# A six-stage Perceiver block on one core: key chunks, joined norms, load order, filler matmuls and fp32r bias rows

**Trace summary.** The page is one execution under the profiler, slowest core; times in us unless marked ns, Lnnn a source line. Parts: engine busy times, 40 slices in busy tenths (PEclk is TensorE's granted clock), DMA queues, the critical chain, the costliest instruction groups (busy, mean ns, idle before and its releaser), DMA issues.

```text
span 487.1 us, 8361 instructions
## 1 busy us (share of the span) xinstructions
PE 415.5 (85%) x3276; PEld 319.0 (65%) x3276; DVE 341.8 (70%) x870; ACT 193.6 (40%) x406; POOL 64.4 (13%) x88
## 2 busy tenths in 40 slices
PE   0998899999999997431878987899999897999996
PEld 0897788888898887210433442566666554699995
DVE  5496899977667622689972235888995687876764
ACT  3464723513523101112400112887885043256761
POOL 4128068590000000000010000000000100000000
PEclk9999999999999999555957999999999998999999
DMA  8990200000000200997061589514203200009910
GB/s 270 353 256 2 87 1 1 1 1 0 2 0 1 86 1 21 384 377 254 1 210 49 182 280 357 213 50 131 89 3 98 77 1 1 0 8 339 306 41 24
DMA packets 37177, 55.55 MB, mean 114 GB/s; under 512 B 1016, under 2 KB 31240, under 8 KB 37136
## 3 DMA queue, kind: packets, MB, share of 16 engines
q1 hardware_dynamic: 37136, 54.99, 33.6%
HBM read 54.72 MB, written 0.26 MB: 113 GB/s over the span
## 4 chain that ended last, share of the span: by engine, by line
PE 66%; DVE 21%; issue 8%; ACT 3%; POOL 1%; DMA 1%; POOLq 0%; DVEq 0%
PE bank L1676 11%; PE scores L1639 9%; PE scores L2186 6%; PE scores L1998 4%; PE bank L2032 3%; PE scores L1658 3%; PE scores L2204 2%; PE bank L2014 2%; PE bank L2204 2%; PE scores L1571 2%; PE scores L2014 2%; PE scores L1928 2%; PE bank L1692 1%; PE scores L1888 1%; PE bank L1678 1%
## 5 line engine op out<-in xcount | busy, mean ns | idle before, releaser
L660 ACT ACTIVATE sb_prob<-scores,sb_nmax 128x1024 f32<-128x1024 f32 x16 | 17.8, 1113 | 56.3 <-DVE sb_nmax L970 56.2
L1639 PE MATMUL scores<-sb_cols_hi,sb_qs 128*128 128x512 f32 x128 | 38.7, 404 | 1.1 <-ACT sb_prob L662 1.1
L522 POOL TENSOR_TENSOR sb_rstd<-sb_var,sb_half 128x2 f32<-128x2 f32 x8 | 5.6, 704 | 242.5 <-DVE sb_var L864 242.4
L1534 PE MATMUL scores<-sb_identb 128*128 128x512 bf16 x88 | 21.8, 403 | 12.7 <-DVE sb_pt L1214 12.7
L964 DVE TENSOR_REDUCE sb_mx<-scores 128x1 f32<-128x1024 f32 x16 | 19.6, 1223 | 15.8 <-PE scores L1644 15.7
L1676 PE MATMUL bank<-sb_pt,sb_ctx 128*128 128x256 f32 x128 | 29.0, 379 | 0.0
L1639 PEld LDWEIGHTS scores<-sb_cols_hi,sb_qs 128*128 128x128 f32 x128 | 22.9, 188 | 6.4 <-ACT sb_prob L662 1.3
L1676 PEld LDWEIGHTS bank<-sb_pt,sb_ctx 128*128 128x128 f32 x128 | 23.7, 190 | 2.9
L1534 PEld LDWEIGHTS scores<-sb_identb 128*128 128x128 bf16 x88 | 8.9, 104 | 25.4 <-issue 17.2
L821 ACT ACTIVATE sb_arena_q<-scores,sb_cols 128x128 f32<-128x128 f32 x64 | 21.6, 373 | 6.1 <-PE scores L2186 4.9
L1998 PE MATMUL scores<-sb_xnt,sb_arena_q 32*128 32x512 f32 x128 | 18.2, 639 | 3.4 <-DVE sb_mxd L1323 2.9
(11 more groups left out here) (510 smaller groups left out, 1176.7 us busy)
## 6 DMA issues: line engine op xcount, KB each, us to landing
sb_ctx<-in_ctx SPq DMA_DIRECT2D x6, 1024.0 KB, 7.4
sb_xnt<-in_ctxt SPq DMA_DIRECT2D x8, 512.0 KB, 4.1
sb_ring<-in_w1b SPq DMA_DIRECT2D x4, 1024.0 KB, 8.0
sb_ring<-in_w2b SPq DMA_DIRECT2D x4, 1024.0 KB, 9.9
sb_wA<-in_w1b SPq DMA_DIRECT2D x4, 1024.0 KB, 5.1
sb_wA<-in_w2b SPq DMA_DIRECT2D x4, 1024.0 KB, 8.3
sb_ring<-in_w2a SPq DMA_DIRECT2D x3, 1024.0 KB, 7.5
sb_ring<-in_w1a SPq DMA_DIRECT2D x2, 1024.0 KB, 7.2
```

The lines of the kernel that those rows point to most:

```text
L1534: mm(bank, identb[:, :], identb[:, :].unsqueeze(1).broadcast_to([P, 4, P]), start=True, stop=True)
L1639: mm(bk(j), qs[k % 2][:, part, c, :], columns[:, c, j * 512:(j + 1) * 512], start=n == 0, stop=n == 3 * KC - 1)
```

**Old kernel.**

| what | value |
|---|---|
| median of three runs | 489.38 us (489.19 to 493.21) |
| profiled execution, its own time | 488.86 us |
| its span | 487.1 us |
| busy: TensorE, VectorE, ScalarE, GpSimd | 415.5, 341.8, 193.6, 64.4 us |
| granted TensorE clock, mean of the span | 0.939 |
| 60 to 100 us: TensorE, VectorE busy | 40.00, 37.23 of 40 us |
| 100 to 134 us: TensorE, VectorE busy | 34.00, 24.90 of 34 us |
| granted clock at 194-206, 206-218, 218-230, 230-250 us | 0.58, 0.50, 0.50, 0.76 |
| mean of the 8 instructions of the global maxima (L1785, 128 columns, fp32) | 501 ns |
| mean of a transpose of the same shape in the attention (L1658) | 273 ns |
| eight filler matmuls (L1534) from 257.32 us on | 3.59 us |

**Task.**

```python
x = x + xattn0(ctx, _layernorm(x))   # normalises its latents once more: ln = _layernorm(_layernorm(x))
x = x + int_attn(_layernorm(x))      # int8 fake-quantised, integer softmax, four per-tensor maxima
x = x + experts0(_layernorm(x))      # its own norm again; 8 experts, 32 rows each, biases b1, b2
x = x + xattn1(...); x = x + spectral_attn(...); x = x + experts1(...)

# xattn0: B=4, 64 latents, 1024 context rows, 8 heads of 128, width 256
xn, ln = _layernorm(ctx), _layernorm(latents)
q = ln @ Wq + bq
k, v = split(concat([xn, ln]) @ Wkv + bkv)     # 1024 + 64 = 1088 keys
out = softmax(q k^T / sqrt(128)) v @ Wo + bo
```

**Modification.** Five parts. The first attention splits the 1088 keys into three chunks of 384, 384 and 320 columns, one to a bank, all in three fp32r passes; 64 columns of the third bank are filled once with a large negative number, so that one maximum and one exponential cover all three banks. Where two norms follow one another (start, experts), both come from one set of statistics: `var` and `var * (1 + eps) + eps * eps` go through one power on GpSimd. The query weights load ahead of the first context block; TensorE runs 17 filler matmuls at the start, ScalarE an early exponential, and two of the context preparations move in between the folded queries. Filler matmuls are set around the waits of the integer attention and ahead of the experts. Bias rows of the first experts become fp32r in two parts, high and low, on 40 partitions (GpSimd makes them during the first attention), and their matmuls move behind the transposes of x.

```diff
+KEY_BANKS, CHUNK = 3, 384
+BIAS_ROWS = 32 + E
+WARM = 17
@@ loads @@
+            sp.dma_start(wq0, wq0_in.rearrange("(k p) n -> p k n", p=P)).then_inc(sem["wq0"], 16)
             load_ctx(0)
-            sp.dma_start(wq0, wq0_in.rearrange("(k p) n -> p k n", p=P)).then_inc(sem["wq0"], 16)
@@ GpSimd @@
-                pool.tensor_copy(xnt[:, b % 2, :, S:S0], lnt[:, :, b * N:(b + 1) * N]).then_inc(sem["latcols"], 1)
+                latents, hi = lnt[:, :, b * N:(b + 1) * N], cols_hi[:, b % 2, :, S:S0]
+                link(pool.tensor_copy(hi, latents))
+                pool.tensor_tensor(cols_lo[:, lo_place[b], :, S:S0], latents, hi.bitcast(F32), ALU.subtract).then_inc(sem["latcols"], 1)
...
+            def bias_tables():
...
+                link(pool.tensor_copy(bias_rows[32:BIAS_ROWS, :], erows[32:BIAS_ROWS, 0:F + C]))
+                pool.tensor_tensor(bias_rows[32:BIAS_ROWS, :], erows[32:BIAS_ROWS, 0:F + C],
+                                   bias_rows[32:BIAS_ROWS, :].bitcast(F32), ALU.subtract).then_inc(sem["consts"], 1)
@@ ScalarE @@
+            act.activation(tiny[:, 14:15], ones[:, 0:1], ACT.Exp)
...
-                act.activation(prob[:, k % 2, 0:S].rearrange("p (j n) -> p j n", j=2), scores[:, 0:2, :], ACT.Exp,
-                               bias=nmax[:, k:k + 1], accum_out=sums[:, k, 0:1])
-                act.activation(prob[:, k % 2, S:S0], scores[:, 2, 0:N], ACT.Exp,
-                               bias=nmax[:, k:k + 1], accum_out=sums[:, k, 1:2]).then_inc(sem["exp_done"], 1)
+                act.activation(prob[:, k % 2, :].rearrange("p (j n) -> p j n", j=KEY_BANKS), scores[:, 0:KEY_BANKS, 0:CHUNK], ACT.Exp,
+                               bias=nmax[:, k:k + 1], accum_out=sums[:, k, 0:1]).then_inc(sem["exp_done"], 1)
@@ VectorE @@
+            def double_norm(src, meanwhile=None):
+
+                v.bn_stats(stats[:, 0, :], src[:, 0, :])
+                link(v.bn_stats(stats[:, 1, :], src[:, 1, :]))
+                v.bn_aggr(mv[:, 0, :], stats[:, 0, :])
+                link(v.bn_aggr(mv[:, 1, :], stats[:, 1, :]))
+                v.tensor_scalar(var[:, 0:T], mv[:, 0:T, 1], EPS, None, ALU.add)
+                v.tensor_scalar(var[:, T:2 * T], mv[:, 0:T, 1], 1.0 + EPS, EPS * EPS, ALU.mult, ALU.add).then_inc(sem["var_ready"], 1)
...
+            def normed(dst, src, lo):
+
+                for t in range(T):
+                    ins = v.tensor_scalar(dst[:, t, :], src[:, t, :], mv[:, t, 0:1], rstd[:, lo + t:lo + t + 1], ALU.subtract, ALU.mult)
+                return ins
@@ start @@
-            layer_norm(x, xl, None, softplus_inputs)
-            layer_norm(xl, xa, "lat")
+            double_norm(x, softplus_inputs)
+            normed(xa, x, T).then_inc(sem["double_norm"], 1)
@@ max_a @@
-                v.tensor_reduce(mx2[:, k, 0:1], scores[:, 0:2, :], XY, ALU.max)
-                link(v.tensor_reduce(mx2[:, k, 1:2], scores[:, 2, 0:N], X, ALU.max))
...
-                link(v.tensor_reduce(nmax[:, k:k + 1], mx2[:, k, :], X, ALU.max, negate=True))
+                link(v.tensor_reduce(nmax[:, k:k + 1], scores[:, 0:KEY_BANKS, 0:CHUNK], XY, ALU.max, negate=True))
@@ experts @@
-            layer_norm(x, xl, None)
-            layer_norm(xl, xa, "norm_out")
+            double_norm(x)
+            normed(xa, x, T).then_inc(sem["norm_out"], 1)
+            normed(xl, x, 0).then_inc(sem["double_norm"], 1)
@@ TensorE, start @@
+            filler = ones[:, :].bitcast(BF16)
+            for _ in range(WARM):
+                mm(bk(7), filler[:, 0:P], filler[:, 0:P].unsqueeze(1).broadcast_to([P, 4, P]), start=True, stop=True)
...
-            for f in range(4):
-                prep(0, f)
             pe.wait_ge(sem["wkt0"], 16)
             for h in range(H0):
+                if h == 4:
+                    prep(0, 0)
+                    prep(0, 1)
...
+            prep(0, 2)
+            prep(0, 3)
@@ scores_a @@
-                for j in range(2):
-                    if r == 0:
+                if k == 0:
+                    mm(bk(2)[:, S0 - 2 * CHUNK:CHUNK], identb[:, :], masked_b[:, :], start=True, stop=True)
+                for j in range(KEY_BANKS):
+                    part = slice(j * CHUNK, min((j + 1) * CHUNK, S0))
...
-                        part, columns = passes[a]
-                        mm(bk(j), qs[k % 2][:, part, c, :], columns[:, c, j * 512:(j + 1) * 512], start=n == 0, stop=n == 3 * KC - 1)
...
-                for c in range(KC):
-                    ins = mm(bk(2)[:, 0:N], qf[:, c, b, 2 * r:2 * r + 2, :].rearrange("p h n -> p (h n)"), xnt[:, b % 2, c, S:S0],
-                             start=c == 0, stop=c == KC - 1)
+                        q, columns = passes[a]
+                        ins = mm(bk(j)[:, 0:part.stop - part.start], qs[k % 2][:, q, c, :], columns[:, c, part],
+                                 start=n == 0, stop=n == 3 * KC - 1, skip_group_check=j == 2)
@@ integer attention, TensorE @@
+            keep_clock(bk(0), 20)
             global_max()
+            keep_clock(bk(0), 7)
             pe.wait_ge(sem["norm_out"], 1)
...
+            keep_clock(bk(0), 2)
             pe.wait_ge(sem["xT"], 1)
...
+            keep_clock(bk(6), 12)
             global_max()
+            keep_clock(bk(6), 12)
...
+            keep_clock(bk(4), 2)
             pe.wait_ge(sem["kbd_done"], 2)
...
+            keep_clock(bk(4), 13)
             global_max()
...
+            keep_clock(bk(4), 13)
             global_max()
+            keep_clock(bk(4), 8)
             pe.wait_ge(sem["ob_done"], 1)
@@ experts, TensorE @@
+            keep_clock(bk(7), 23)
...
-            hidden_bias(0, 0)
-            hidden_bias(0, 1)
-            output_bias(0)
-            output_bias(1)
-            pe.wait_ge(sem["x_done"], 4)
-            hidden_bias(1, 0)
-            hidden_bias(1, 1)
-            keep_clock(bk(7), 8)
-            turn_x(xa, 2)
+            turn_x(xa, 2, hidden_biases)      # after the transposes: 3 of the 4 hidden biases
...
             ins.then_inc(sem["xa_psum"], 1)
+            hidden_bias(1, 1)
+            output_bias(0)
+            output_bias(1)
```

More of the change, by code:

```diff
@@ L119, in perceiver @@
         causal_b = sb("causal_b", [P, N], BF16)
-        expert_rows = sb("expert_rows", [E, 2, P])
+        expert_rows = sb("expert_rows", [BIAS_ROWS, 2, P])
+        expert_low = sb("expert_low", [BIAS_ROWS, 2, P])
+        expert_pick = sb("expert_pick", [BIAS_ROWS, 2, P], F32R)
+        bias_rows = sb("bias_rows", [BIAS_ROWS, F + C], F32R)
         earlier = sb("earlier", [P, E, E])
         half = sb("half", [P, KT])
+        masked_b = sb("masked_b", [P, KEY_BANKS * CHUNK - S0], BF16)
         integer_consts = sb("integer_consts", [P, 2])
@@ L128, in perceiver @@
         rows = sb("rows", [P, len(ROWS) * C])
-        erows = sb("erows", [E, F + 2 * C])
+        erows = sb("erows", [BIAS_ROWS, F + 2 * C])
         small = sb("small", [P, len(SMALL), KC, C])
@@ L177, in perceiver @@
         qb = sb("qb", [P, TILES_A])
-        at_w, at_q = nc.sbuf_base, nc.sbuf_base + 4 * (4 * 2048 + 2 * 4096)
-        wA = sb("wA", [P, 4, 2048])
+        at_w, at_q = nc.sbuf_base, nc.sbuf_base + 4 * (4 * KC * S0 + 2 * 4096)
+        wA = sb("wA", [P, 4, KC * S0])
+        wA_flat = wA[:, :, :].rearrange("p a n -> p (a n)")
         at_ring = nc.sbuf_base
@@ L193, in perceiver @@
         at_prob = nc.sbuf_base
-        prob = sb("prob", [P, 2, S0])
+        prob = sb("prob", [P, 2, KEY_BANKS * CHUNK])
         at_pt = nc.sbuf_base
@@ L212, in ctx @@
             return ctx01[:, i, :, :] if i < 2 else (ctx2, ctx3)[i - 2]
[L214 to L218, removed]
+        wq0 = wA[:, 0, 0:2048].rearrange("p (k n) -> p k n", k=KC)
+        ctx3 = wA[:, 0, 0:2048].rearrange("p (k n) -> p k n", k=KT)
+        wkt0 = wA[:, 1, 0:2048].rearrange("p (h n) -> p h n", h=H0)
+        wv0 = wA[:, 2, 0:2048].rearrange("p (k n) -> p k n", k=KC)
+        wo0 = wA[:, 3, 0:2048].rearrange("p (h n) -> p h n", h=H0)
         qt = arena_o[:, :].rearrange("p (h n) -> p h n", h=H0)
@@ L221, in perceiver @@
         qf = arena_q[:, :].rearrange("p (k b h n) -> p k b h n", k=KC, b=B, h=H0)
-        u = [a.rearrange("p (k h n) -> p k h n", k=KC, h=H0) for a in (arena_u[:, :], wA[:, 1, :])]
+        u = [a.rearrange("p (k h n) -> p k h n", k=KC, h=H0) for a in (arena_u[:, :], wA[:, 1, 0:2048])]
         qs = [nc.alloc_sbuf_tensor_at(f"sb_qs{i}", [P, 2, KC, P], F32R, offset=at) for i, at in enumerate((at_xt, at_xl))]
@@ L277, in perceiver @@
         smd = [prob[:, i, 0:S] for i in range(2)] + [arena_q[:, (2 + i) * S:(3 + i) * S] for i in range(2)] + \
-              [wA[:, i // 2, i % 2 * S:(i % 2 + 1) * S] for i in range(4)]
+              [wA_flat[:, i * S:(i + 1) * S] for i in range(4)]
         ptd = [pt[:, :, :, :].rearrange("p a k n -> p (a k n)")[:, i * 1024:(i + 1) * 1024] for i in range(4)] + \
@@ L374, in _ @@
```

(93 more changed lines are left out.)

20 lines of the change are left out of this document (10 added, 10 removed).

**Predicted.** Bounds: a serial chain until first scores, TensorE in the first attention, VectorE's short operations in the integer attention, TensorE's queue ahead of the experts. Savings 5 + 2 + 3 + 6.5 = 16.5 us give 473 us, range 467 to 481.

**Effect.** New time over old: 0.9725, so faster.

The changed kernel takes 478.88 us, median of four runs (475.94 to 481.71); the kernel before, timed with it, takes 491.29 us (489.19 to 494.78). The ratio is 0.9725, interval 0.9681 to 0.9770: 2.75% faster (the quotient of the two medians, 0.9747, lies inside that interval). The profiled execution took 481.58 us, its span is 479.7 us, against 488.86 and 487.1 before. It is one of the two longer of the four runs (the others took 475.94 and 476.17), while the trace of the kernel before is of one of its shorter ones; so the two traces lie 7.4 us apart where the medians lie 12.4 us apart, and the table shows where the rest is missing.

A forecast was written before the change was run, and what follows sets the result against it.

The forecast's parts named there:

- this term, 6.5 us: Ahead of the first experts: with one norm and biases behind the transposes, these start at about 254 us, 6.5 us less.
- transposes stand behind biases, a second norm and eight fillers: Ahead of the experts: x is normed once by 253.8 us, but these hold its transposes until 260.7 us.
- forecast 5 us: Start: earlier latents and faster query instructions, limited next by the normed context, so 5 us of 5.5 counted.
- 7.5 were forecast: Start: with TensorE warmed by fillers and weights arriving first, the 32 query instructions take 7.5 us instead of 10.15.
- the size of the limit behind them: Start: the normed context, loaded later, becomes the limit, so 5 us of the 5.5 is counted.
- forecast 1.5 us for the scores: First attention: shorter matmuls without full-precision latents save 0 to 3.4 us over 16 tiles; 1.5 taken.
- time follows columns: First attention: TensorE's time goes with columns carried, 2.98 us a tile instead of 2.80 + 0.39; no chance given.
- each instruction keeps its overhead: First attention: eighteen shorter matmuls keep a per-instruction overhead, 3.2 us a tile; no chance given.
- The 0.5 us for shorter maxima in the first tiles: First attention: the shorter maximum and exponential count only in the first tiles, 0.5 us less.
- forecast 3 us: Integer attention: clock-holding fillers halve four global maxima of 0.80 us on TensorE and shorten other products, 3 us less.
- The fillers fitted into the waits: Integer attention: the fillers fit into the waits if they run at the high clock; no separate size given.
- The way to the other side: First attention pitch stays 0.233 us, 16 us more; fillers at 0.43 us add 5: about 494 us, chance of slower 0.03.

**Why the prediction was right, and where its terms were off.**

The forecast was 473 us from 489.38, 16.5 us less, with a range of 467 to 481. The kernel takes 478.88 us, against 491.29 for the kernel before in the same comparison: 12.4 us less. Direction and range held; the gain was forecast a third too large, and the terms missed in both directions.

**Main cause of the measured gain: TensorE's queue ahead of the first experts no longer runs at 1.2 GHz with full-precision biases in front of the transposes.** From the last projection of the integer attention to the transposes of the normed x it took 13.18 us before and takes 6.58 us, 6.6 of the 11.8 us by which the changed trace leads when these transposes start. What they wait for now is x itself: TensorE waits 1.00 us for it. The size forecast for this term, 6.5 us, was right; the reasons given for it were short of one. The prediction named one norm in place of two and the biases behind the transposes. Runs took the parts of it apart ("fp32r, behind" stands for three things that changed together: rows in two fp32r parts, their place behind the transposes, and 23 fillers instead of 8):

| fillers in the integer attention | biases | norms | projection to transposes |
|---|---|---|---|
| no (kernel before) | full precision, first | two | 13.18 us |
| no | full precision, first | one | 13.19 us |
| yes | full precision, first | one | 8.56 us |
| no | fp32r, behind | one | 7.57 us |
| yes | fp32r, behind | two | 9.01 us |
| yes (changed kernel) | fp32r, behind | one | 6.58 us |

One norm alone gives nothing: x is ready earlier and waits for TensorE. Fillers in the integer attention, with which the clock is at 2.4 GHz at the projection, give 4.6 us with the old biases, because the first four bias instructions behind the projection then take 1.98 and not 3.78 us. Cheap biases behind the transposes give 5.6 us at the lower clock. Either of the two clears most of the queue, both together give 6.6, and the norm's 2.4 us come only after that. With both undone the whole kernel took 486.20 us, a ratio of 0.9870 to the kernel before against 0.9725 with the whole change: about half of the gain was lost. With only the biases in full precision and first again it took 480.80 us, without only the integer attention's fillers 481.41; the intervals of these two overlap the changed kernel's, so what they cost is read from the stretches alone. Moving the biases without changing their precision, and leaving out the 23 fillers, were not tried, so which of the three things behind "fp32r, behind" is needed is not shown. The step "transposes stand behind biases, a second norm and eight fillers" held for the order of work and missed that the biases' length was the clock's. The Trainium skill, "TensorE: Matmul & The Clock Gate", section "What's actually happening", says that the array's default state is throttled and activity releases it, and names 1.2 and 2.4 GHz as the two states; the traces agree, with 1.98 against 3.78 us for the same four instructions.

**Start: forecast 5 us, measured 3.2, of which 1.1 was left at the fourth tile.** The latents' normalisation starts at 6.98 and not 9.42 us and the query products take 7.17 us where 7.5 were forecast: both right. Before, ScalarE took over a head of four such products every 1.7 us at first and every 0.86 us at the end; now it does so every 0.86 us throughout. Whether the 17 fillers do this or the earlier weights was not tried apart, but before TensorE's wait ahead of these products was for ScalarE and not for weights. The granted clock cannot tell, as it reads 1.00 from the first microsecond in both traces. The step that failed is the size of the limit behind them. The forecast named the normed context, loaded later, as the next limit and took 0.5 us off for it without a sum; it took 2.3 of the 5.5. The first context block keeps VectorE waiting until 11.09 us, 1.0 us later than before, and its statistics, norm and two smaller tasks last until the conversion of the columns starts at 20.72 us. Before, that conversion started at 24.00 us, behind the query products; this difference of 3.3 us is the whole gain of the start. The order of loads alone was not tried, so its price is read from the wait: in the seven traces with the new order the statistics begin at 10.8 to 12.4 us, against 10.07 in the one with the old. Then TensorE waits 2.40 us before the first scores, and the first two tiles run partly at 1.2 GHz (4.59 and 4.53 us against 3.0 to 3.2). The forecast had no term for that. With ten fillers in that wait the tiles took 3.04 and 3.23 us and the fourth tile came 1.9 us earlier, but with the same ten fillers and the attention of before the clock fell in the second tile all the same (5.49 us for twelve matmuls), and in one of five traces without them the first tile took 3.04 us too. What takes the clock there is open; what it costs is shown.

**First attention: forecast 1.5 us for the scores, measured 2.7 over the 13 tiles that ran at full clock.** The estimate stood between "time follows columns" (3.4 us for 16 tiles) and "each instruction keeps its overhead" (none). It follows columns: 3.00 against 3.19 us a tile, and 144.45 against 141.80 us from the fourth tile on with only the attention put back. The mechanism was right, the size taken halfway between two cases of which one could have been chosen from the trace: the mean pitch of twelve 512-column matmuls, 2.80 / 12 = 0.233 us, is already close to the 0.216 us that an instruction of the context product took (16 in 3.46 us), so hardly any fixed overhead was left to keep. The 0.5 us for shorter maxima in the first tiles cannot be told apart from what the clock cost there.

**Integer attention: forecast 3 us, measured 1.4.** The maxima fell from 0.80 to 0.49 us on TensorE, 0.3 each and not 0.4, 1.2 us for four. The other products shortened the path by 0.8 us between the first and second maximum (8.99 us before, 7.91 after, 0.3 of it the maximum) and by nothing behind that, where TensorE's waits end with VectorE. That makes 2.0 us; 0.6 of it was lost again because the 22 fillers that both kernels have ahead of the last maximum took 7.44 us in this execution and 6.66 before. Where two variants with the same integer attention met these 22 fillers at 6.66 and 6.61 us, the stage took 48.5 us, 2.0 less than before. The mis-sized step is the three microseconds for maxima and products together, of which 2.0 were there. The fillers fitted into the waits, as forecast, and without them the stage took 50.82 us in two traces instead of 49.10.

**Behind the experts: forecast nothing, and the trace lost 4.4 us, the times less.** In the profiled execution the last two stretches took 1.4 and 3.0 us longer than before, with a granted clock of 0.83 from 388 to 408 us, where the kernel before has 0.91 in its 400 to 420. It does not belong to the change: the code there is the same in all variants, and with the biases first the last stretch took 76.44 us, with ten more fillers 76.39, before 76.32, and without integer fillers 79.21. That the four runs of the changed kernel stand in two pairs, at 476 and 481.6 us, fits this; the shorter ones have no trace that could show it. The Trainium skill, "TensorE: Matmul & The Clock Gate", section "What's actually happening", calls the warm-up of the clock at a kernel's start run-variable; the traces show the like late in the kernel, with the same 20 fillers at 6.05 us in this execution and 4.48 us in five others.

**The way to the other side** that the forecast named, a pitch that does not fall with the length of the matmuls and fillers at half the clock, did not come about: a matmul of the three chunks took 3.00 / 18 = 0.167 us and not 0.233, and the 23 fillers took 5.13 us, 0.22 each. Its sum of 494 us still counted the gain of 1.5 us in the attention that this case takes away; with the same figures it comes to 495.

**What to carry to other kernels.**

A stretch that TensorE's own queue holds has to be priced at the clock that was granted in it: before counting what cheaper or moved matmuls save, see whether holding the clock through the stage ahead saves the same time, since the two gains overlap (4.6 and 5.6 us alone, 6.6 together). Shortening the producer of a wait is worth nothing while the waiter is still in its own queue; look at which of the two is ready last, and remeasure after each step. When one profile shows a loss far behind the edit, compare the same stretch over several executions before looking for its cause.

**What the runs showed of the hardware.**

- fp32r matmuls against fresh weights of 128 columns: eighteen of 384 and 320 columns (6,528 columns) take 3.00 us, twelve of 512 (6,144 columns) 2.80 us, all at 2.4 GHz: 0.46 ns a column in both, with no visible price for splitting.
- A bias of 512 columns on 8 rows in full precision costs two instructions: the four instructions of two biases took 3.78 us at 1.2 GHz and 1.98 us at 2.4 GHz. In fp32r on 40 rows three biases take 0.96 us together.
- The clock can be at 1.2 GHz in tiles in which TensorE is busy all the time (4.53 us for a tile of 3.0, from 35.68 us on), after waits of 0.7 to 2.4 us ahead of them. The same stretch kept 2.4 GHz in the kernel before, whose waits there were of 0.5 to 0.6 us, and in one of two kernels with fillers in the longer wait. With the biases in full precision and first it fell to 0.50 at 247 us although TensorE had had no wait since 242.1 us.
- Equal code can meet the clock differently from run to run: the 22 fillers behind a wait of 12.75 us took 6.61 to 7.83 us in eight traces, the 20 ahead of the end 4.48 us in five and 6.02 to 6.66 in three.
- A power on GpSimd took 0.70 to 0.73 us for 128x2 numbers, 1.02 for 128x4 and 1.64 to 1.77 for 128x8.
